# Macaron layer on one core: the first job's key and query heads projected between the feed-forward positions, the last pair's tokens handed on tile by tile, four scale buffers

## The chip, the core and the metric

The kernel runs on one core of a Trainium2 chip. The metric is the device time of one execution in microseconds. Engines are named as in the profile: PE (TensorE, matmul), DVE (VectorE), ACT (ScalarE), POOL (GpSimd), SP (SyncE, which here issues all DMAs).

## The reference, cut to what matters

One transformer layer in "macaron" form on 8 sequences of 256 tokens with 512 features:

```python
x = x + 0.5 * ffn(layernorm(x))     # base product + top-2 of 28 low-rank adapters
x = x + attn(layernorm(x))          # 32 query heads, 8 key/value heads, head size 128
x = x + 0.5 * ffn(layernorm(x))     # the same weights again

# attn: weights are 4-bit codes with one scale per 128 input rows
w = (codes - 8) * repeat(scales, 128)
q, k, v = x @ wq, x @ wk, x @ wv    # q and k rotated (rope), causal softmax
out = softmax(q k^T / sqrt(128) + mask) v ; return out @ wo
# ffn: logits = x gate^T; top 2, softmax; out = x base^T + sum_e g_e (x A_e^T) B_e
```

## The kernel before, in words

All tokens stay in SBUF in `x`, 16 tiles of 128 tokens. A float32 product is made of two or three passes with operands split into a high and a low part: ACT writes the high part (`split_hi`, L547), DVE the low one (`split_lo`, L753).

**Feed-forward positions.** Phase 0 (the first feed-forward) runs over eight pairs of tiles, one pair a position, p = 0 to 7 (`ffn_position`). In a position PE makes the gate and adapter products (`gate_lora`, into bank `ge_ps`), transposes the next pair's tokens, makes the base product into `y_ps`, transposes the gated adapter features `hg` just ahead of the base product's last step (L400; this waits for DVE's chain of small gate operations, L757 to L799), then transposes the previous pair's normalised tokens `xh2` (L358) and makes the adapter output product. The previous pair is then handed on: ACT and DVE copy its transposed tokens from PSUM to `xT_hi` and `xT_lo` (`hand_on`), from which the attention projections are made. In each position DVE also updates `x` (L831), takes statistics (L719), and computes the inverse square root in small steps (`variances`, L727, and `root_steps`, L733 to L748), interleaved with the gates' steps (`in_turn`).

**Attention.** A job is one key/value head with two sequences (a "duo"): 32 jobs, two items a job, 64 items. Each job needs six units: key K, four query heads Q to Q+3, value V. A unit (`unit`) is four chunks of two 512-column products on PE, each in a PSUM bank. ACT evicts the first chunk with its scale (`first_chunk`, L623), DVE adds the other three (`chunks`, L867). Key and query units are then rotated: SP copies swapped halves to `swap` by DMA (`swap_halves`, L316 and L317), POOL makes three operations (`rotate`, L998, L999, L1002), in the order of the units. Item i has three places a, b and c for units of the next job (`units_of`), and one more unit, the key of the job after, stands in c of an odd item. In an item come scores (L460), softmax (ACT L630, L640), transposes of the probabilities (L467, L474), the value product and the output projection (`out_project`), whose result DVE adds to `x`.

**Between the two.** After position 7, PE makes units K, Q, Q+1 of job 0, waits for the last pair's normalised tokens, transposes them, and makes Q+2, Q+3, V and the next job's K. Then come the scores of item 0. The output weights of the first group (`ready("o", 0, h)`: DVE dequantises in `scl`, L878, ACT makes the high part, POOL the low one, L1009) are prepared for all four heads ahead of item 0 on ACT and DVE.

**What sets the order.** Each engine's order is written out by hand; semaphores tie them together. SP's queue is in order too: `piece` loads 256 KB of codes (`raw`, three slots) and, for output weights, 256 KB of scales (`scl`, two slots) and waits until the slot's earlier piece is used, and whatever stands behind it in SP's queue waits with it:

```python
for u in range(UNITS):
    piece("q", 0, u)
piece("o", 0, 0)
for r in FIRST_ROPED:
    swap_halves(r)
```

In the last group of jobs the pieces loaded are those of the second feed-forward's weights (`LAST_READY`, L297), in items 57 to 60. PSUM banks of units go round a ring of three (`bank_of`, `bank_free`).

Of the kernel before, what the change touches and what calls it, by code (L numbers as in the profile page):

```python
# [2 lines left out]

# [38 lines left out]
FW = DC * (D + EW) + 2 * D  # L42
FPIECES = -(-FW // W)
F_BASE = [c * (D + EW) for c in range(DC)]
F_IN = [c * (D + EW) + D for c in range(DC)]
F_LORA = [DC * (D + EW) + c * D for c in range(2)]
# [17 lines left out]

def fill_order():


    order = [(n, c) for n in FIRST_UNITS for c in range(DC)]
    for i in range(ITEMS):
        for k, n in enumerate(units_of(i)):  # L70
# [4 lines left out]
    return order  # L75


FILLS = fill_order()
FILL = {x: k for k, x in enumerate(FILLS)}
# [19 lines left out]
RAWS, SCLS, SWAPS = 3, 2, 2  # L99


def build(nc, x_in, qkv_codes, o_codes, o_scales, qkv_scales, f_weights, cos_q, sin_q, cos_k, sin_k,
          mask_in, ident_in, iota_in, out):
    with ExitStack() as ctx:
# [61 lines left out]
        hg = q_flat[:, 2 * D:2 * D + 2 * ER]  # L166
        xh2 = q_flat[:, 4 * D:6 * D]
# [9 lines left out]
        ge_ps, ht_ps = ps[:, 1024:1536], ps[:, 1536:2048]  # L177
        p_ps = [ge_ps, ht_ps, ps[:, 3584:4096]]
        xt_ps, xt2_ps = ps[:, 2048:3072], ps[:, 3072:4096]
# [60 lines left out]
        def bank_of(f):  # L240
            return p_ps[f % 3]

        def bank_free(eng, f):

            if f < 3:
                return
            n, c = FILLS[f - 3]
            if n is None:
                eng.wait_ge(vl_done, c + 1)
            elif c == 0:  # L250
                eng.wait_ge(ev0_done, n + 1)
            else:
                eng.wait_ge(ev_done, 3 * n + c)

# [23 lines left out]
        def _(sp):  # L278
# [70 lines left out]
        def _(pe):  # L349
# [28 lines left out]
            def ffn_position(phase, p):  # L378
# [16 lines left out]
                for t in range(2):  # L395
                    for c in range(DC):
                        if (t, c) == ((1, DC - 1) if phase == 0 else (1, DC // 2)):
                            pe.wait_ge(hg_done, n)
                            for k in range(4):
                                mm = pe.transpose(ht_ps[0:KC, k * P:(k + 1) * P], hg[:, k * KC:(k + 1) * KC], ident[:, :])  # L400
                            mm.then_inc(ht_done, 1)
                        mm = split_product(y_ps[t], tokens(phase, t, c), weights(phase, F_BASE[c], D), c == 0, False)
# [16 lines left out]
                mm.then_inc(ffn_done, 1)  # L419

# [4 lines left out]
            def unit(n):  # L425
# [4 lines left out]
                if g == 0:  # L430
                    pe.wait_ge(xT_done, 2 * duo + 2)
                for c in range(DC):
                    f = FILL[n, c]
                    bank_free(pe, f)
                    pe.matmul(bank_of(f), codes[:, u, c, :], xT_hi[:, duo, c, :], start=True, stop=False,  # L435
                              skip_group_check=True)
                    pe.matmul(bank_of(f), codes[:, u, c, :], xT_lo[:, duo, c, :], start=False, stop=True,  # L437
                              skip_group_check=True).then_inc(p_done, 1)

            def value_transposes(j):  # L440
                f = FILL[None, j]
                pe.wait_ge(ev_done, 3 * (UNITS * j + V) + 3)
                bank_free(pe, f)
                for k in range(2 * HALVES):
                    mm = pe.transpose(bank_of(f)[:, k * P:(k + 1) * P], vT[:, k * P:(k + 1) * P], ident[:, :])  # L445
                mm.then_inc(vt_done, 1)

            def scores(i, t):
                j, s = divmod(i, 2)
                pe.wait_ge(rope_done, ROPED * (j + 1))  # L450
                if t == 0:
# [628 lines left out]
```

## Time and profile before

| | us |
|---|---|
| median of 3 runs | 1436.84 (1433.29 to 1439.39) |
| profiled execution, its time | 1434.23 |
| its span, first to last instruction | 1432.4 |
| PE busy | 1370.0 (96%) |
| DVE busy | 1128.6 (79%) |
| ACT busy | 875.8 (61%) |
| POOL busy | 663.5 (46%) |

The mean granted clock of PE is 0.988 of full speed. Busy shares are means over the whole span; the stages differ, which the rows below show by stretch. A row of a timeline gives start and duration in us, the engine, the line, the operation, output and inputs, and in brackets how long the engine was idle ahead of it and what ended that. An "x8" behind a row means eight instructions in that time.

### The profile page before, as it was taken

What the parts mean: (1) busy time and instruction counts of PE and PEld (TensorE: products, weight loads), DVE (VectorE), ACT (ScalarE), POOL (GpSimd) and SP (SyncE); (2) the same over time, 40 slices, a digit from 0 to 9 for tenths busy, and PEclk for the clock granted to TensorE, in tenths of its full rate; (3) what the DMA queues carried; (4) which work ended last, traced back from release to release, by engine and by line L of the source; (5) the groups of instructions that cost most, each with busy time, mean ns of one, the idle gap of its engine ahead of it and who ended that gap; (6) DMA issues with size and microseconds to landing.
All of it is one profiled execution on the core that took longest, in us unless ns stands there. A gap on an engine that the chain in (4) does not pass through costs nothing.

```text
span 1432.4 us, 20495 instructions
## 1 busy us (share of the span) xinstructions
PE 1370.0 (96%) x6784; PEld 1100.3 (77%) x6784; DVE 1128.6 (79%) x2030; ACT 875.8 (61%) x2328; POOL 663.5 (46%) x524
## 2 busy tenths in 40 slices
PE   6996599999999999999999999999999999998998
PEld 5885477777777777777777777777777777777887
DVE  6677578888888888888888888888888888876664
ACT  5663366666666666666666666666666666666351
POOL 0002455555655565556555655565556555660000
PEclk9999799999999999999999999999999999999999
DMA  6000222212221222122212222222222222220011
GB/s 227 16 16 23 66 67 74 75 37 67 74 74 38 67 74 69 43 65 69 73 46 63 65 72 53 55 66 73 56 51 66 72 59 53 67 52 1 30 45 45
DMA packets 49578, 85.99 MB, mean 60 GB/s; under 512 B 7617, under 2 KB 8513, under 8 KB 49473
## 3 DMA queue, kind: packets, MB, share of 16 engines
q1 hardware_dynamic: 49472, 84.68, 22.0%
q8 instruction: 55, 0.90, 0.3%
q14 instruction: 51, 0.41, 0.1%
HBM read 38.52 MB, written 4.19 MB: 30 GB/s over the span
## 4 chain that ended last, share of the span: by engine, by line
PE 83%; DVE 7%; ACT 4%; POOL 2%; DMA 2%; issue 1%; SPq 0%; DVEq 0%; POOLq 0%; ACTq 0%
PE ps L352 14%; PE ps L354 14%; PE ps L353 14%; PE ps L460 12%; PE ps L435 11%; PE ps L437 10%; PE ps L474 3%; DVE qT L867 3%; PE ps L467 2%; ACT qT L623 2%; PE ps L445 1%; PE ps L358 1%; DMA swap<-qT 1%; DVE bn L719 1%; POOL swap L999 1%
## 5 line engine op out<-in xcount | busy, mean ns | idle before, releaser
L867 DVE SCALAR_TENSOR_TENSOR qT<-ps,qks,qT 128x512 f32<-128x512 f32 x384 | 287.8, 750 | 79.2 <-ACT qT L623 51.4
L435 PE MATMUL ps<-xT_hi,codes 128*128 128x512 f32 x768 | 328.9, 428 | 10.0 <-ACT qT L623 8.4
L437 PE MATMUL ps<-xT_lo,codes 128*128 128x512 f32 x768 | 302.5, 394 | 0.0
L998 POOL TENSOR_TENSOR qT<-qT,cosq 128x512 f32<-128x512 f32 x128 | 165.1, 1290 | 268.5 <-DMA swap<-qT 268.4
L630 ACT ACTIVATE probs<-ps,nmax 128x128 f32<-128x128 f32 (+1 forms) x512 | 207.9, 422 | 102.5 <-DVE nmax L894 102.5
L352 PE MATMUL ps<-w_hi,oT_hi 128*128 128x512 f32 (+1 forms) x544 | 228.7, 420 | 0.9 <-DVE oT_lo L753 0.9
L547 ACT ACTIVATE oT_hi<-ps 128x512 fp32r<-128x512 f32 (+1 forms) x144 | 86.0, 597 | 226.2 <-PE ps L354 187.0
L435 PEld LDWEIGHTS ps<-xT_hi,codes 128*128 128x128 f32 x768 | 145.1, 189 | 94.7 <-ACT qT L623 45.0
L354 PE MATMUL ps<-w_lo,oT_hi 128*128 128x512 f32 (+1 forms) x544 | 213.1, 392 | 0.0
L353 PE MATMUL ps<-w_hi,oT_lo 128*128 128x512 f32 (+1 forms) x544 | 212.4, 390 | 0.0
L460 PE MATMUL ps<-kT,qT 128*128 128x128 f32 (+1 forms) x1024 | 194.4, 333 | 9.2 <-POOL qT L1002 9.1
L640 ACT ACTIVATE probs<-probs,rinv 128x128 f32<-128x128 f32 (+1 forms) x512 | 194.6, 462 | 9.2 <-DVE rinv L898 9.2
L460 PEld LDWEIGHTS ps<-kT,qT 128*128 128x128 f32 x1024 | 163.6, 193 | 40.5 <-POOL qT L1002 16.5
L998 POOL TENSOR_TENSOR kT<-kT,cosk 128x512 f32<-128x512 f32 x32 | 41.3, 1291 | 330.4 <-DMA swap<-kT 330.4
L753 DVE TENSOR_TENSOR oT_lo<-ps,oT_hi 128x512 fp32r<-128x512 f32 (+1 forms) x144 | 98.8, 686 | 96.1 <-ACT oT_hi L547 96.1
L1002 POOL TENSOR_TENSOR qT<-qT,swap 128x512 f32<-128x512 f32 x128 | 165.4, 1292 | 18.7 <-POOL swap L999 0.4
L999 POOL TENSOR_TENSOR swap<-swap,sinq 128x512 f32<-128x512 f32 x128 | 165.5, 1293 | 0.0
L437 PEld LDWEIGHTS ps<-xT_lo,codes 128*128 128x128 f32 x768 | 145.7, 190 | 20.2
L753 DVE TENSOR_TENSOR pT_lo<-ps,pT_hi 128x512 fp32r<-128x512 f32 (+1 forms) x200 | 134.7, 704 | 5.8 <-ACT pT_hi L547 3.3
L623 ACT ACTIVATE qT<-ps,qks 128x512 f32<-128x512 f32 x128 | 88.2, 689 | 80.7 <-PE ps L437 80.7
L894 DVE TENSOR_REDUCE nmax<-ps 128x4 f32<-128x512 f32 (+1 forms) x128 | 122.6, 958 | 4.4
L547 ACT ACTIVATE pT_hi<-ps 128x512 fp32r<-128x512 f32 (+1 forms) x200 | 115.3, 612 | 17.5 <-PE ps L467 15.6
(95 smaller groups left out, 2424.4 us busy)
## 6 DMA issues: line engine op xcount, KB each, us to landing
swap<-qT SPq DMA_DIRECT2D x256, 128.0 KB, 2.3
raw<-qkv_codes SPq DMA_DIRECT2D x48, 256.0 KB, 3.0
raw<-o_codes SPq DMA_DIRECT2D x32, 256.0 KB, 2.9
scl<-o_scales SPq DMA_DIRECT2D x32, 256.0 KB, 3.5
swap<-kT SPq DMA_DIRECT2D x64, 128.0 KB, 2.3
out<-x SPq DMA_DIRECT2D x8, 512.0 KB, 2.8
x<-x_in SPq DMA_DIRECT2D x1, 2560.0 KB, 13.2
qT<-f_weights SPq DMA_DIRECT2D x8, 256.0 KB, 6.0
```

Source lines behind the costliest of these rows:

```text
L352: pe.matmul(to, a_hi, b_hi, start=first, stop=False, skip_group_check=True)
L353: pe.matmul(to, a_lo, b_hi, start=False, stop=False, skip_group_check=True)
L354: return pe.matmul(to, a_hi, b_lo, start=False, stop=last, skip_group_check=True)
L435: pe.matmul(bank_of(f), codes[:, u, c, :], xT_hi[:, duo, c, :], start=True, stop=False, skip_group_check=True)
L437: pe.matmul(bank_of(f), codes[:, u, c, :], xT_lo[:, duo, c, :], start=False, stop=True, skip_group_check=True).then_inc(p_done, 1)
L460: mm = pe.matmul(s_ps[:, at:at + w], qT[:, j & 1, h, s * S + t * P:s * S + (t + 1) * P], kT[:, j & 1, s * S:s * S + w], start=True, stop=T ...
L547: act.activation(to, src, ACT.Copy).then_inc(done, 1)
L630: mm = act.activation(probs[:, at:at + w], s_ps[:, at:at + w], ACT.Exp, bias=nmax[:, t, h:h + 1], accum_out=rsum[:, t, h:h + 1])
L640: mm = act.activation(probs[:, at:at + w], probs[:, at:at + w], ACT.Copy, scale=rinv[:, t, h:h + 1])
L753: dve.tensor_tensor(to, src, f32(hi), ALU.subtract).then_inc(done, 1)
L867: dve.scalar_tensor_tensor(out=to, in0=bank_of(FILL[n, c]), scalar=scale_of(n, c), in1=to, op0=ALU.mult, op1=ALU.add).then_inc(ev_done, 1)
L998: pool.tensor_tensor(q, q, cos[:, :].unsqueeze(1).to_broadcast([P, 2, S]), ALU.mult).then_inc(cosm_done, 1)
```

## The change

Units K to Q+3 of job 0 are made between the feed-forward positions: K behind position 3, Q and Q+1 behind 4, Q+2 behind 5, Q+3 behind 6 (`EARLY`). Behind position 7 come V, the next job's K and now also its Q (`FIRST`). Thus every unit of the items stands one place earlier, and item 61 has one unit only. Early units use the banks of gates (`GE`) and of adapter features (`HT`) and one further bank twice (`RING`); PE waits ahead of writing the gate and adapter banks until an early unit's chunk in them is evicted (`early_read`).

The hand-on goes tile by tile through one bank. The second tile's transposes stand behind the adapter output product and wait for the first tile's low part. The last pair's two tiles are transposed into `y_ps` behind the scores of item 0 and handed on within item 0.

The gate and adapter columns of the weights fill the first two of eight pieces, which are loaded ahead of the second pair of tokens; the base columns follow. `hg` and `xh2` lie in other buffers. There are four scale buffers; three output pieces are loaded ahead of the first swaps and prepared ahead of item 0, the fourth within item 0. The conversions of the next group's codes in items 4 and 5 of a group are divided 2 and 3.

```diff
@@ units and banks
     if i % 2 == 0:
-        n = [UNITS * j + Q, UNITS * j + Q + 1, UNITS * j + Q + 2]
+        n = [UNITS * j + Q + 1, UNITS * j + Q + 2, UNITS * j + Q + 3]
     else:
-        n = [UNITS * j + Q + 3, UNITS * j + V, UNITS * (j + 1) + K]
+        n = [UNITS * j + V, UNITS * (j + 1) + K, UNITS * (j + 1) + Q]
...
-FIRST_UNITS = list(range(UNITS + 1))
+EARLY = {3: [K], 4: [Q, Q + 1], 5: [Q + 2], 6: [Q + 3]}
+FIRST = [V, UNITS + K, UNITS + Q]
+GE, HT, RING = 2, 3, 7
...
+    for p in sorted(EARLY):
+        for n in EARLY[p]:
+            for c, bank in enumerate((RING, GE, HT, RING)):
+                put((n, c), bank)
+    ring = itertools.cycle((HT, RING, GE))
...
-READY = {1: [("o", 0)], 2: [("o", 1)], 3: [("o", 2)], 4: [("q", 1), ("q", 0), ("q", 2)],
-         5: [("q", 3), ("q", 4)], 6: [("q", 5), ("o", 3)]}
+READY = {1: [("o", 0)], 2: [("o", 1)], 3: [("o", 2)], 4: [("q", 0), ("q", 1)],
+         5: [("q", 2), ("q", 3), ("q", 4)], 6: [("q", 5), ("o", 3)]}
...
-RAWS, SCLS, SWAPS = 3, 2, 2
+RAWS, SCLS, SWAPS = 3, 4, 2
...
-        hg = q_flat[:, 2 * D:2 * D + 2 * ER]
-        xh2 = q_flat[:, 4 * D:6 * D]
+        hg = vT[:, 0:2 * ER]
+        xh2 = qT[:, 1, 1:3, :].rearrange("p h t -> p (h t)")
@@ SP
             load_x(0, 1, x_in_pair[0])
             load(first_in, (ident[:], ident_in), (iota[:], iota_in))
+            for f in range(2):
+                sp.dma_start(q_flat[:, f * W:(f + 1) * W], f_weights[f]).then_inc(f_in[f], 16)
             load_x(1, 1, x_in_pair[1])
-            for f in range(FPIECES):
+            for f in range(2, FPIECES):
...
-            piece("o", 0, 0)
+            for h in range(RAWS):
+                piece("o", 0, h)
             for r in FIRST_ROPED:
                 swap_halves(r)
-            for h in range(1, REP):
+            for h in range(RAWS, REP):
                 piece("o", 0, h)
@@ PE
+            def early_read(phase, p, c):
+                if phase == 0 and p in EARLY:
+                    pe.wait_ge(ev_done, 3 * EARLY[p][-1] + c)
             def gate_lora(phase, p):
                 pe.wait_ge(fxl_done, p + phase * PAIRS + 1)
+                early_read(phase, p - 1, 1)
...
                     if p > 1:
-                        pe.wait_ge(xT_done, p - 1)
-                    transposes(xt2_ps, xh2).then_inc(xt2_done, 1)
+                        handed(pe, 2 * p - 3)
+                    tile_transposes(xt2_ps, 0)
...
                 mm.then_inc(ffn_done, 1)
+                if phase == 0 and not first:
+                    handed(pe, 2 * p - 2)
+                    tile_transposes(xt2_ps, 1)
...
             for p in range(PAIRS):
                 ffn_position(0, p)
-            pe.wait_ge(xT_done, PAIRS - 1)
-            for n in FIRST_UNITS[:3]:
+                for n in EARLY.get(p, []):
+                    unit(n)
+            for n in FIRST:
                 unit(n)
-            pe.wait_ge(xh2_done, PAIRS)
-            transposes(xt_ps, xh[0]).then_inc(xt2_done, 1)
-            for n in FIRST_UNITS[3:]:
-                unit(n)
-            pe.wait_ge(xT_done, PAIRS)
             for t in range(HALVES):
                 scores(0, t)
+            pe.wait_ge(xh2_done, PAIRS)
+            pe.wait_ge(upd_done, PAIRS)
+            for t in range(2):
+                tile_transposes(y_ps[t], t)
@@ ACT, in a position
+                if behind and not last:
+                    hand_on(2 * p - 2, xt2_ps)
                 if ahead:
                     norm(p + 2, xh[phase], 0, xh_done)
-                if behind:
-                    hand_on(p - 1, xt_ps if last else xt2_ps)
+                if behind and not last:
+                    hand_on(2 * p - 1, xt2_ps)
@@ ACT, in an item
                 exps(i, 0, range(REP))
+                if i == 0:
+                    for t in range(2):
+                        hand_on(2 * PAIRS - 2 + t, y_ps[t])
@@ ACT, in order
                 if p < UNITS:
                     ready("q", 0, p)
-            act.wait_ge(const_in, 16 * NDMA_CONST)
-            for n in FIRST_UNITS[:3]:
+                if p == min(EARLY):
+                    act.wait_ge(const_in, 16 * NDMA_CONST)
+                for n in EARLY.get(p, []):
+                    first_chunk(n)
+            for n in FIRST[:1]:
                 first_chunk(n)
             ffn_position(0, PAIRS)
-            for n in FIRST_UNITS[3:]:
+            for n in FIRST[1:]:
                 first_chunk(n)
-            for h in range(REP):
+            for h in range(RAWS):
                 ready("o", 0, h)
@@ DVE, in a position
                     variances(c, lo, hi)
+                if phase == 0 and last:
+                    for f in FIRST[:1]:
+                        chunks(f)
@@ DVE, in order
                 ffn_position(0, p)
-            dve.wait_ge(const_in, 16 * NDMA_CONST)
-            for n in FIRST_UNITS[:3]:
+                if p == min(EARLY):
+                    dve.wait_ge(const_in, 16 * NDMA_CONST)
+                for n in EARLY.get(p, []):
+                    chunks(n)
+                if p == PAIRS - 2:
+                    for h in range(RAWS):
+                        dequant("o", 0, h)
+            ffn_position(0, PAIRS)
+            for n in FIRST[1:]:
                 chunks(n)
...
```

## Rows read from the trace of the kernel before

**Rows 1.** the span in 40 equal slices, from the page of the profile: tenths of busy PE

```profile
PE   6996599999999999999999999999999999998998
```

**Rows 2.** stretches; columns: stretch, us, busy per engine (instructions), PEclk, DMA share, GB/s

```profile
110.00:120.00 10.00, 10.00 (x57) 8.61 (x56) 8.49 (x31) 5.26 (x7) 0.00 (x0) 1.00 0.01 2
...
160.00:170.00 10.00, 7.13 (x22) 5.80 (x22) 1.42 (x1) 0.63 (x1) 8.04 (x7) 0.66 0.43 124
...
1140.00:1160.00 20.00, 19.79 (x100) 15.68 (x99) 16.31 (x26) 13.33 (x38) 8.64 (x7) 1.00 0.31 79
...
1248.00:1264.00 16.00, 12.46 (x53) 9.67 (x52) 9.19 (x15) 6.19 (x23) 10.06 (x8) 0.89 0.18 50
```

**Rows 3.** timeline of PE: the transposes that follow positions 3, 6 and 7

```profile
67.20 1.03 PE L358 MATMUL ps<-ident,qT 128*128 128x128 f32 x8
...
108.67 1.04 PE L358 MATMUL ps<-ident,qT 128*128 128x128 f32 x8
...
121.25 1.03 PE L358 MATMUL ps<-ident,qT 128*128 128x128 f32 x8
```

**Rows 4.** timeline of ACT, DVE and SP behind position 3

```profile
68.32 1.51 ACT L556 ACTIVATE probs<-x,nmr,rstd 128x512 f32<-128x512 f32 x2
...
69.73 1.01 ACT L547 ACTIVATE xT_hi<-ps 128x1024 fp32r<-128x1024 f32 x1
...
70.64 0.62 ACT L605 ACTIVATE codes<-raw 128x512 fp32r<-128x512 int32 x1
...
71.28 0.33 SPq L299 DMA_DIRECT2D raw<-o_codes  x1
...
70.77 1.22 DVE L753 TENSOR_TENSOR xT_lo<-ps,xT_hi 128x1024 fp32r<-128x1024 f32 x1 [1.09 <-ACT xT_hi L547]
...
71.91 1.28 DVE L719 BATCH_NORM_STATS2 bn<-x 128x6 f32<-128x512 f32 x2
...
79.27 0.69 DVE L799 TENSOR_TENSOR qT<-ps,gate 128x224 f32<-128x224 f32 x2
```

**Rows 5.** timeline of one projection unit (key, job 0) through PE, ACT, DVE, SP and POOL

```profile
125.04 0.40 PE L435 MATMUL ps<-xT_hi,codes 128*128 128x512 f32 x1
...
125.77 0.69 ACT L623 ACTIVATE kT<-ps,qks 128x512 f32<-128x512 f32 x1 [2.42 <-PE ps L437]
...
126.61 2.47 DVE L867 SCALAR_TENSOR_TENSOR kT<-ps,qks,kT 128x512 f32<-128x512 f32 x3 [2.00 <-PE ps L437]
...
129.11 0.52 SPq L316 DMA_DIRECT2D swap<-kT  x1
...
132.10 1.27 POOL L998 TENSOR_TENSOR kT<-kT,cosk 128x512 f32<-128x512 f32 x1 [131.66 <-DMA swap<-kT]
```

**Rows 6.** timeline of DVE and POOL: small DVE operations without and beside POOL

```profile
78.33 0.15 DVE L742 TENSOR_SCALAR ln_t<-ln_s 128x4 f32<-128x4 f32 x1
...
138.70 1.18 DVE L742 TENSOR_SCALAR ln_t<-ln_s 128x2 f32<-128x2 f32 x1
...
138.60 1.26 POOL L1002 TENSOR_TENSOR qT<-qT,swap 128x512 f32<-128x512 f32 x1
...
170.81 0.69 DVE L878 SCALAR_TENSOR_TENSOR scl<-raw,scl 128x512 f32<-128x512 int32 x1 [6.08 <-DMA scl<-o_scales]
...
378.21 1.32 DVE L878 SCALAR_TENSOR_TENSOR scl<-raw,scl 128x512 f32<-128x512 int32 x1
```

**Rows 7.** timeline of PE and ACT up to the exponentials of item 0

```profile
143.92 1.97 PE L358 MATMUL ps<-ident,probs 128*128 128x128 f32 x8 [11.15 <-ACT probs L556]
...
174.71 0.37 ACT L630 ACTIVATE probs<-ps,nmax 128x128 f32<-128x128 f32 x1
```

**Rows 8.** timeline of SP, POOL and PE late in the attention

```profile
1243.90 0.47 SPq L316 DMA_DIRECT2D swap<-qT  x1
...
1248.39 1.28 POOL L998 TENSOR_TENSOR qT<-qT,cosq 128x512 f32<-128x512 f32 x1 [3.71 <-DMA swap<-qT]
...
1252.35 1.25 PE L460 MATMUL ps<-kT,qT 128*128 128x128 f32 x8 [3.32 <-POOL qT L1002]
```

More of the change, by code:

```diff
@@ L2 @@
 from contextlib import ExitStack
+import itertools
 import numpy as np
@@ L40 @@
 ROPED = 5
[L42 to L46, printed above, removed]
+F_IN = [c * EW for c in range(DC)]
+F_BASE = [2 * W + c * D for c in range(DC)]
+F_LORA = [2 * W + (DC + c) * D for c in range(2)]
+FW = 2 * W + (DC + 2) * D
+FPIECES = FW // W
 GO = REP * D
@@ L55, in units_of, with bank_plan, put @@
     if i % 2 == 0:
-        n = [UNITS * j + Q, UNITS * j + Q + 1, UNITS * j + Q + 2]
+        n = [UNITS * j + Q + 1, UNITS * j + Q + 2, UNITS * j + Q + 3]
     else:
-        n = [UNITS * j + Q + 3, UNITS * j + V, UNITS * (j + 1) + K]
+        n = [UNITS * j + V, UNITS * (j + 1) + K, UNITS * (j + 1) + Q]
     return [x if x < UNITS * JOBS else None for x in n]
-FIRST_UNITS = list(range(UNITS + 1))
-def fill_order():
-    order = [(n, c) for n in FIRST_UNITS for c in range(DC)]
+EARLY = {3: [K], 4: [Q, Q + 1], 5: [Q + 2], 6: [Q + 3]}
+FIRST = [V, UNITS + K, UNITS + Q]
+FIRST_UNITS = [n for p in sorted(EARLY) for n in EARLY[p]] + FIRST
+assert FIRST_UNITS == list(range(UNITS + 2))
+GE, HT, RING = 2, 3, 7
+def bank_plan():
+    plan, last, before = {}, {}, {}
+    def put(x, bank):
+        plan[x], before[x] = bank, last.get(bank)
+        last[bank] = x
+    for p in sorted(EARLY):
[3 more added lines that the diff above has]
+    ring = itertools.cycle((HT, RING, GE))
+    order = [(n, c) for n in FIRST for c in range(DC)]
     for i in range(ITEMS):
@@ L74, in fill_order @@
                 order.append((None, i // 2))
-    return order
-FILLS = fill_order()
-FILL = {x: k for k, x in enumerate(FILLS)}
-READY = {1: [("o", 0)], 2: [("o", 1)], 3: [("o", 2)], 4: [("q", 1), ("q", 0), ("q", 2)],
-         5: [("q", 3), ("q", 4)], 6: [("q", 5), ("o", 3)]}
+    for x in order:
+        put(x, next(ring))
+    return plan, before
+BANK, BEFORE = bank_plan()
+READY = {1: [("o", 0)], 2: [("o", 1)], 3: [("o", 2)], 4: [("q", 0), ("q", 1)],
+         5: [("q", 2), ("q", 3), ("q", 4)], 6: [("q", 5), ("o", 3)]}
 LAST_READY = {1: [0, 1], 2: [2, 3], 3: [4, 5], 4: [6, 7]}
@@ L398, in ffn_position @@
                             pe.wait_ge(hg_done, n)
+                            early_read(phase, p - 1, 2)
                             for k in range(4):
@@ L401, in ffn_position @@
                             mm.then_inc(ht_done, 1)
+                        if phase == 0 and first and t == 0:
+                            pe.wait_ge(wl_done, (F_BASE[c] + D) // W)
                         mm = split_product(y_ps[t], tokens(phase, t, c), weights(phase, F_BASE[c], D), c == 0, False)
@@ L419, in ffn_position, with tile_transposes @@
                 mm.then_inc(ffn_done, 1)
+                if phase == 0 and not first:
+                    handed(pe, 2 * p - 2)
+                    tile_transposes(xt2_ps, 1)
+            def tile_transposes(to, t):
+                for k in range(DC):
+                    mm = pe.transpose(to[:, k * P:(k + 1) * P], xh2[:, t * D + k * P:t * D + (k + 1) * P], ident[:, :])
+                mm.then_inc(xt2_done, 1)
             def first_transposes(phase):
@@ L481, in values @@
                     pe.wait_ge(acc_done[t], i)
+                else:
+                    handed(pe, 2 * PAIRS - 2 + t)
                 for kc in range(t + 1):
@@ L579, in ffn_position @@
                 if behind:
-                    norm(p - 1, xh[0] if last else xh2, 2, xh2_done)
+                    act.wait_ge(xt2_done, 2 * p - 2)
+                    norm(p - 1, xh2, 2, xh2_done)
                 if not last:
@@ L620, in first_chunk @@
             def first_chunk(n):
-                f = FILL[n, 0]
                 act.wait_ge(p_done, DC * n + 1)
-                act.activation(features(n), bank_of(f), ACT.Copy, scale=scale_of(n, 0)).then_inc(ev0_done, 1)
+                act.activation(features(n), bank_of((n, 0)), ACT.Copy, scale=scale_of(n, 0)).then_inc(ev0_done, 1)
             def exps(i, t, heads):
@@ L663, in item @@
                 normalise(i, 1, range(2, REP))
+                if i == 0:
+                    for h in range(RAWS, REP):
+                        ready("o", 0, h)
                 for piece in ready_in(i):
@@ L849, in ffn_position @@
                         split_lo(fx_lo[phase], xt_ps, fx_hi[phase], fxl_done)
-                if behind:
-                    hand_on(p - 1, xt_ps if last else xt2_ps)
+                if behind and not last:
+                    for t in range(2):
+                        hand_on(2 * p - 2 + t, xt2_ps)
             def ffn_lo(f):
@@ L912, in item @@
                 inverse(i, 0)
+                if i == 0:
+                    for t in range(2):
+                        hand_on(2 * PAIRS - 2 + t, y_ps[t])
                 if a is not None:
@@ L917, in item @@
                 inverse(i, 1)
+                if i == 0:
+                    for h in range(RAWS, REP):
+                        dequant("o", 0, h)
                 for kind, g, k in ready_in(i):
@@ L1019, in _ @@
                 rotate(r)
-            for h in range(REP):
+            for h in range(RAWS):
                 ready_lo("o", 0, h)
             for i in range(ITEMS):
+                if i == 0:
+                    for h in range(RAWS, REP):
+                        ready_lo("o", 0, h)
                 for r in roped_of(i):
```

79 lines of the change are left out of this document (39 added, 40 removed).

## The prediction, made before the changed kernel ran

> **What bounds the kernel now.** I read the page first. Its 40 slices show TensorE (PE) at nine tenths or more almost throughout, with one hole in the fourth and fifth slice and smaller ones at the start and near the end [rows 1]. The stretches then tell what the plateaus are: in the middle of the attention PE is busy 19.79 of 20 us, so nothing can be won there without taking work off PE. Late in the feed-forward positions it is 10.00 of 10, but at 160 to 170 us it is 7.13 of 10, at a mean granted clock of 0.66 [rows 2]. The timeline of PE gives the marks that I count from: "M" is the start of the eight transposes that follow a position's base product, at 67.20 (M3), 108.67 (M6) and 121.25 (M7) [rows 3]. From M7 to the first exponential of item 0 at 174.71 the kernel takes 53.5 us, though PE has little to do; the longest wait in it is 11.15 us before 143.92 [rows 7]. This is what the change attacks. The second reading is the timeline of ACT, DVE and SP in one position [rows 4]: a position before the last two lasts 14.0 us because the order is closed through DVE, not through PE: ACT's normalisation at M+1.1, its hand-on at M+2.5 (1.01 us), DVE's hand-on at M+3.6 (1.22 us), then the statistics at M+4.7 and the gates, whose product ends at 79.96, M+12.8. So whatever delays DVE behind M delays the next M by the same time. The last reading is near the end, where PE waits on a rotation [rows 8].
>
> **Start of the kernel.** Gate and adapter columns now stand in the first two weight pieces, which are loaded ahead of the second token pair. PE's first gate products lose some waits for pieces, while the second pair's statistics come a little later. The first of these products cannot start before the first pair's tokens are split, and that is on neither of the moved transfers. I take 0, with bounds of -1 and +1.
>
> **The hand-on in tiles, positions 1 and 2.** The second tile's transposes now come after the adapter products, which end about M+3.8, so ACT can take that tile only at about M+4.3 instead of being through with both at M+3.5. A tile costs ACT about half of 1.01 us and DVE about half of 1.22 us, each with a small start of its own: ACT to M+4.9, DVE to M+5.6 instead of M+4.8, so some 0.85 later [rows 4]. Two positions: **+1.7**.
>
> **One unit behind position 3.** A unit takes 0.73 us from PE's first product to ACT, 0.7 on ACT, and three DVE operations of 0.82 us spacing, 2.47 in all [rows 5]. Behind the second tile ACT still converts a piece of codes (0.62) and then evicts the first chunk at M+5.5 to M+6.2; DVE's three end at M+8.7, and only then do the next statistics start, instead of at M+4.7: **+3.9**. PE's 1.9 us for the unit and its wait for the gate bank end earlier than that, so PE doesn't set it.
>
> **Two units behind position 4.** The first and the last chunk of a unit share one bank here, and so does the next unit's first. That one waits for the last DVE eviction of the unit before, then 0.73 to ACT, 0.7 on ACT, 2.47 on DVE: 3.9 more. **+7.9** with the rounding.
>
> **Behind position 5, and the queue.** Without anything else the unit costs +3.2 here: 3.9 less 0.7 that DVE had in hand, an estimate from PE being the full engine in this stretch [rows 2]. But SP's queue decides when rotations run. The first three pieces of the output weights now stand ahead of the first swap, and the third of them waits for the sixth codes to be converted, which ACT does behind position 5; the first of them waited for the fourth codes in the same manner and was issued just behind that conversion, 71.28 after 70.64 plus 0.62 [rows 4]. So the rotations of all units of positions 3 to 5 start behind position 5. A swap normally takes 3.0 us from issue to GpSimd (POOL) [rows 5]; late in the kernel, with a 256 KB load ahead of it, 4.5 [rows 8]. With 512 KB ahead, POOL starts at about M5+11.5 and works four rotations of three operations of 1.27 us each: 15.2 us without a pause, across the small operations of position 6.
>
> These operations wait for POOL. The same tensor_scalar takes 0.15 us alone and 1.18 beside a POOL operation, and ends as that one ends; an operation of the output weights takes 0.69 alone and 1.32 beside POOL [rows 6]. Position 6 has 13 small operations that read SBUF alone (six of the square root's chain, seven of the gates'), 12 of them after POOL's start. In the rows about 3.5 pass per rotation of 3.8 us. The gate product would end at M5+26.1 instead of M5+15.6: +10.5. Bounds: 0, if the rotations miss the chain, and 15.2, all of POOL's time. I stand near the count, since before the change the square root's chain of the last position was slowed the same way.
> The Trainium skill (SBUF — State Buffer, Who interferes with whom) says that a DVE instruction with two SBUF inputs, or a copy, cast or tensor_scalar in a two-port mode, and a GpSimd instruction that reads SBUF exclude each other for the whole instruction. The rows show it for the square root's chain and for dequantisation only; by these alone the lock would cost six operations, about 5.3 us, by the page all thirteen. This trace agrees where it can be seen (1.18 against 0.15 us).
> PE then has a hole of more than 8 us, and after such holes it runs slow: at 160 to 170 us, behind one of 5 us, the mean clock was 0.66 [rows 2]. For the few products up to M6 this is +1.0. Sum for position 6: 3.2 + 10.5 + 1.0 = **+14.7**.
>
> **Behind position 6.** The fourth query unit, and three dequantisations of 0.69 us [rows 6] that DVE now does ahead of the position's update: chunks end at M6+7.9, dequantisation at M6+9.9, gates' product at M6+16.5: +5.2 against the PE-bound 12.6 us of before. One rotation still meets the chain (+1.2), and the slow clock delays the adapter products and with them the second tile (+1.5). **+7.9**.
>
> The sum to M7: 1.7 + 3.9 + 7.9 + 14.7 + 7.9 = 36.1, so M7 lies at 157.4.
>
> **From M7 to the exponentials.** Now value unit, next key and next query stand here alone, and the scores need no rotation that isn't long done. ACT and DVE: second tile to M7+5.6, update, statistics and variances to 8.5, value chunks to 11.0, square root's chain, this time without POOL, to 12.2, ACT's normalisation (1.5) to 13.7, key chunks to 16.9, query chunks, after PE at low clock, to 20.2, then the row maximum of the first tile, 1.4: exponentials at M7+22.5. Before it was 53.5: **-31.0**. What goes: the wait of 11.15 us, the scores' wait for rotations, and DVE's waits for output scales, one of which was 6.08 us [rows 6, 7]; three of four pieces are in before. Four scale buffers serve this and nothing later, since the rest isn't bound by it.
>
> **Item 0** takes over two tiles' hand-on (ACT 1.2, DVE 1.4) and one output piece; some lies under PE: **+1.5**, bounds 0 and 3.
>
> **Steady items.** The units keep their number and their PE time; each only moves one place forward. PE is full [rows 2]: 0, bounds -2 and +2.
>
> **Near the end.** A swap issued at 1243.90 behind feed-forward weight pieces reaches POOL at 1248.39, and PE waits 3.32 us for the last rotation before the scores, at 1252.35 [rows 8]; then the clock falls: a mean of 0.89 over 16 us is some 3.5 us at half speed, or 1.8 us lost [rows 2]. With each unit one place earlier, that query's swap is ahead of these pieces: **-5.0**. And item 61 has one unit less; it costs PE 1.9 us, of which I take **-1.5**, as items without units keep waits of their own.
>
> **Sum**: 0 + 36.1 - 31.0 + 1.5 - 5.0 - 1.5 = +0.1. The profiled execution took 1434.23 us with a span of 1432.4; forecast 1434. The median of the runs shown is 1436.84, 0.2% above it. About 0.5%, 7 us, is what a measurement can tell from no change.
>
> **Rivals.**
> 1. **The lock bites less.** If rotations miss the gates' chain (a queue that lets them go earlier or later, or gate operations that don't wait), 10.5 + 1.0 + 1.2 + 1.5 = 14.2 go: 1420. If only the six operations seen in the rows wait, half of it: 1427. For it: no row shows a gate operation beside POOL. Against it: these read SBUF alone like the others. Chance of 1420 to 1427: 0.33.
> 2. **Slower: half clock between the positions.** Each handover with a unit leaves PE idle some 2 us, twice in position 4. If that is enough for the clock to fall, each of the five units is followed by some 3.5 to 4 us at half speed, as near the end [rows 2], +1.9 each: +9.5, 1444. It decides once PE's holes there reach the 3.32 us after which the late scores ran slow [rows 8]. Against it: no row shows the clock falling behind a hole of 2 us. Chance 0.13.
> 3. **The change doesn't shorten the start of the attention**, since item 0's key chunks or the output weights' last piece (ready only within item 0) hold item 1: +8 at most, 1442. Against it: POOL would be through some 5 us before PE asks. Chance 0.05.
> The forecast, within 7 us of before: 0.49; its own range is 1428 to 1441.
>
> Faster by over 0.5%: rival 1 to the end beyond 7 us, 0.32. Slower: rival 2 and part of 3, 0.14. Same: 0.54. Range: from rival 1's far end to rival 2's, 1418 to 1444.
>
> **What will show it.** DVE's small operations at 1.2 us in position 6 and a PE hole of 8 us ahead of its gate transposes; if that hole is under 3 us, rival 1 holds. M7 at about 157; if at 143, rival 1. Exponentials of item 0 22 us behind M7. No wait of PE for POOL near 1250. A granted clock below 0.9 in positions 4 and 5 would mean rival 2. The forecast is wrong above all if the period of steady items changes by more than 0.1 us, as there are 57 of them.

## The result, and the profile after

The changed kernel takes 1419.43 us (median of 4 runs, 1417.53 to 1420.33) against 1436.99 us before: ratio 0.9878, interval 0.9854 to 0.9902. It is 1.2% faster, 17.6 us, where the prediction had put the least that can be told from no change at 7 us. The forecast was 1434, no change that can be measured; the range of 1418 to 1444 held the time, near its lower end. The profiled execution took 1420.14 us with a span of 1418.3, so 14.1 less than the 1434.23 and 1432.4 of before.

The 40 slices of the page after, which answer to [rows 1]: the hole of the fourth and fifth slice is nearly filled.

```profile
PE   6987799999999999999999999999999999998998
```

Three stretches of the kernel after (columns as in [rows 2]): ahead of, within and far behind position 6.

```profile
110.00:120.00 10.00, 9.22 (x55) 7.65 (x56) 6.90 (x10) 5.38 (x8) 0.09 (x1) 1.00 0.32 105
120.00:135.00 15.00, 8.83 (x37) 7.16 (x36) 11.95 (x29) 5.15 (x8) 14.43 (x12) 0.77 0.15 35
1235.00:1260.00 25.00, 24.79 (x125) 19.89 (x124) 20.45 (x33) 18.11 (x51) 14.80 (x13) 1.00 0.24 64
```

PE is idle for 6 of 15 us at 120 to 135 us, at a mean clock of 0.77, while POOL is busy almost throughout. Near 1250, where [rows 2] had a clock of 0.89, it is full.

The marks, from the timelines of PE and ACT, which answer to [rows 3] and [rows 7]: M3, M5, the feature transposes of position 6 with the wait ahead of them, M6, M7, and the first exponential of item 0.

```profile
69.42 0.60 PE L465 MATMUL ps<-ident,qT 128*128 128x128 f32 x4
...
109.29 0.60 PE L465 MATMUL ps<-ident,qT 128*128 128x128 f32 x4
...
131.24 1.10 PE L437 MATMUL ps<-ident,vT 128*112 128x128 f32 x4 [6.17 <-DVE vT L859]
...
133.42 1.05 PE L465 MATMUL ps<-ident,qT 128*128 128x128 f32 x4
...
152.66 0.60 PE L465 MATMUL ps<-ident,qT 128*128 128x128 f32 x4
...
174.45 0.37 ACT L681 ACTIVATE probs<-ps,nmax 128x128 f32<-128x128 f32 x1 [2.28 <-DVE nmax L954]
```

With them and the marks not shown, the 14.1 us can be followed stretch by stretch. "Item n" is the start of the transposes of item n's probabilities.

| stretch | before | after | difference | forecast |
|---|---|---|---|---|
| start to M3 | 67.20 | 69.42 | +2.2 | +1.7 |
| M3 to M4 (one unit) | 14.00 | 17.89 | +3.9 | +3.9 |
| M4 to M5 (two units) | 14.00 | 21.98 | +8.0 | +7.9 |
| M5 to M6 (rotations pile up) | 13.47 | 24.13 | +10.7 | +14.7 |
| M6 to M7 | 12.58 | 19.24 | +6.7 | +7.9 |
| M7 to the exponentials | 53.46 | 21.79 | -31.7 | -31.0 |
| exponentials to item 1 | 25.48 | 28.32 | +2.8 | +1.5 |
| item 1 to item 59 | 1044.70 | 1036.45 | -8.3 | 0 |
| item 59 to item 60 | 23.44 | 18.31 | -5.1 | -5.0 |
| item 60 to item 61 | 17.48 | 15.44 | -2.0 | -1.5 |
| item 61 to the end | 146.6 | 145.3 | -1.3 | 0 |

The pile is plain in the timelines of SP, POOL and DVE (answering to [rows 4, 6]): SP issues the third output piece at 114.82 and only behind it the key's swap; POOL starts 4.2 us later and works nearly 16 us without a pause, the first 10.6 us of it until the last small operation of position 6 has ended.

```profile
114.82 0.33 SPq L326 DMA_DIRECT2D raw<-o_codes  x1
...
115.67 0.52 SPq L343 DMA_DIRECT2D swap<-kT  x1
...
119.91 1.28 POOL L1066 TENSOR_TENSOR kT<-kT,cosk 128x512 f32<-128x512 f32 x1 [119.47 <-DMA swap<-kT]
...
126.52 1.26 POOL L1070 TENSOR_TENSOR qT<-qT,swap 128x512 f32<-128x512 f32 x1
...
125.17 1.21 DVE L796 TENSOR_TENSOR ln_t<-ln_r 128x2 f32<-128x2 f32 x1
...
126.31 0.16 DVE L840 TENSOR_SCALAR den<-egap 128x2 f32<-128x2 f32 x1
...
126.62 1.18 DVE L802 TENSOR_SCALAR ln_t<-ln_s 128x2 f32<-128x2 f32 x1
```

A tensor_tensor (L796) takes 1.21 us, the tensor_scalar of the square root's chain (L802) 1.18, as that one did beside POOL before. But the tensor_scalar between them (L840) passes in 0.16, since it comes just as one POOL operation ends. Of the 13 operations that the prediction counted (reciprocals, maxima and index searches are not among them, and none of these waited), eight waited, two of these only in part (0.49 and 0.77 us), and five passed.

The biggest difference to the forecast is in the steady items. PE's weight load for the scores of a new job, before, with its wait, and the starts of items 1 and 59:

```profile
1177.15 0.97 PEld L460 LDWEIGHTS ps<-kT,qT 128*128 128x128 f32 x8 [0.52 <-POOL qT L1002]
...
200.19 0.60 PE L467 MATMUL ps<-ident,probs 128*128 128x128 f32 x4
...
1244.89 0.60 PE L467 MATMUL ps<-ident,probs 128*128 128x128 f32 x4
```

and after:

```profile
1171.56 1.08 PEld L508 LDWEIGHTS ps<-kT,qT 128*128 128x128 f32 x8
...
202.77 0.60 PE L515 MATMUL ps<-ident,probs 128*128 128x128 f32 x4
...
1239.22 0.60 PE L515 MATMUL ps<-ident,probs 128*128 128x128 f32 x4
...
1243.21 1.05 PE L508 MATMUL ps<-kT,qT 128*128 128x128 f32 x8
...
1257.53 0.60 PE L515 MATMUL ps<-ident,probs 128*128 128x128 f32 x4
```

Before, at every change of job the scores found the last query's rotation unfinished: the wait of 0.52 us stands at the weight load, not at the matmul, which shows none, and in the view of waits it was the row of L460 on POOL, 31 times, 16.5 us in all. One of the 31 is the wait near the end (3.75 us at the weight load, 3.32 at the matmul, [rows 8]); the other 30 are short, 0.23 to 0.88 us and mostly 0.4. After, no row of this kind is left. The last three rows also show the end of the 3.32 us wait of [rows 8]: from item 59 at 1239.22 to item 60 at 1257.53 are 18.3 us, and the scores at 1243.21 wait for nothing.

### The profile page after: what moved, and what is told of

It is laid out like the page before. It is cut to its first block, busy times and chain, and to the rows that moved or that the text cites. A ratio compares the mean times of both kernels' runs of the same rounds, so it can differ in the third digit from the quotient of the medians.

```text
span 1418.3 us, 20529 instructions
## 1 busy us (share of the span) xinstructions
PE 1362.8 (96%) x6784; PEld 1101.6 (78%) x6784; DVE 1135.0 (80%) x2038; ACT 876.3 (62%) x2336; POOL 663.4 (47%) x524
## 4 chain that ended last, share of the span: by engine, by line
PE 87%; DVE 8%; ACT 3%; issue 1%; DMA 0%; SPq 0%; DVEq 0%; ACTq 0%
PE ps L382 15%; PE ps L384 14%; PE ps L383 14%; PE ps L482 12%; PE ps L508 12%; PE ps L483 11%; PE ps L522 4%; DVE qT L927 2%; PE ps L515 2%; ACT qT L674 2%; PE ps L491 1%; DVE bn L779 1%; PE ps L388 1%; PE ps L437 1%; DVE x L887 1%
## 5 line engine op out<-in xcount | busy, mean ns | idle before, releaser
L508 PE MATMUL ps<-kT,qT 128*128 128x128 f32 (+1 forms) x1024 | 188.5, 327 | 0.0
```

The costliest lines, as they stand in the source:

```text
L508: mm = pe.matmul(s_ps[:, at:at + w], qT[:, j & 1, h, s * S + t * P:s * S + (t + 1) * P], kT[:, j & 1, s * S:s * S + w], start=True, stop=T ...
```

## The experiments

Ratios are to the kernel before, with their intervals. The changed kernel has 0.9878 (0.9854 to 0.9902). Stretches and marks come from one profiled execution of each kernel.

**The order of the units alone.** In the kernel before, only the places of the units:

```diff
-        n = [UNITS * j + Q, UNITS * j + Q + 1, UNITS * j + Q + 2]
+        n = [UNITS * j + Q + 1, UNITS * j + Q + 2, UNITS * j + Q + 3]
...
-        n = [UNITS * j + Q + 3, UNITS * j + V, UNITS * (j + 1) + K]
+        n = [UNITS * j + V, UNITS * (j + 1) + K, UNITS * (j + 1) + Q]
...
-FIRST_UNITS = list(range(UNITS + 1))
+FIRST_UNITS = list(range(UNITS + 2))
```

(with the matching order of the codes' conversions). 

> The kernel before with one part of the change alone: every unit of the items one place earlier (the next job's query stands with V and K in the odd items, and as an eighth unit ahead of item 0). Nothing moves between the positions. Theory 'order': the steady items gain some 8 us, because the job's last query is rotated before the scores ask for it (odd-to-even steps of 18.3 instead of 18.5 us), the late wait of PE for a rotation goes (-5) and item 61 loses a unit (-2); the eighth unit costs 2.5 ahead of item 0. Sum -12 to -13 us, ratio 0.991 to 0.992. Theory 'joint': the steady items gain nothing by the order, only the end gains 7: -4 to -5 us, ratio 0.997.

Measured: 1424.71 us, ratio 0.9911 (0.9889 to 0.9932), as "order" had it. Timeline of PE, items 1, 59 and 60:

```profile
205.01 0.60 PE L467 MATMUL ps<-ident,probs 128*128 128x128 f32 x4
...
1241.36 0.60 PE L467 MATMUL ps<-ident,probs 128*128 128x128 f32 x4
...
1259.63 0.60 PE L467 MATMUL ps<-ident,probs 128*128 128x128 f32 x4
```

Items 1 to 59 take 1036.35 us against 1044.70, with nothing changed in the positions, and no weight load waits for a rotation any more.

**All but the order.** The reverse, in the changed kernel:

```diff
-FIRST = [V, UNITS + K, UNITS + Q]
+FIRST = [V, UNITS + K]
```

with `units_of` and the conversions as before. 

> The changed kernel with the items' units back in their old places, and seven instead of eight units ahead of item 0. All that moves between the positions, the tiles, the banks, the loads and the scale buffers stay as changed. Theory 'order': this loses the steady gain and that of the end, and keeps the joint, which by the trace is worth +31.4 - 31.7 + 2.8 = +2.5, less 2.5 for the unit that it no longer has ahead of item 0: within 3 us of before, ratio 0.998 to 1.002. Theory 'joint': it keeps most of the gain, -10 us, ratio 0.993. In the trace the step from the probabilities' transposes of an odd item to those of the next even one is 18.5 us again under 'order'.

Measured: 1433.39 us, ratio 0.9976 (0.9962 to 0.9991). Items 1 to 59 take 1045.18 us again, and the weight loads wait 31 times for a rotation, 16.7 us in all:

```profile
199.04 0.60 PE L515 MATMUL ps<-ident,probs 128*128 128x128 f32 x4
...
1244.22 0.60 PE L515 MATMUL ps<-ident,probs 128*128 128x128 f32 x4
```

So the order holds two thirds or more of the gain. All the rest, the move between the positions, the tiles and the scale buffers together, is worth some 3 us without the order and some 5 us on top of it (1424.71 to 1419.43).

**All swaps behind position 7.** In the changed kernel, SP waits ahead of the first swap:

```diff
+            sp.wait_ge(ht_done, 8)
             for r in FIRST_ROPED:
                 swap_halves(r)
```

> The changed kernel, and SP waits for the adapter features' transposes of position 7 before the first swap, so that no rotation runs within the positions. If POOL's lock on the small operations of DVE is what stretches position 6, the step M5 to M6 falls from 24.1 to 16 us and M6 to M7 from 19.2 to 17.5, PE's hole of 6.2 us ahead of position 6's feature transposes goes, and these operations take 0.15 us again. Rival: position 6 is long because the unit's evictions delay DVE, then M5 to M6 stays above 22. The rotations (19 us) then lie behind M7 and delay the scores of item 0 and the last square root's chain: the exponentials come at M7+25 to +27 instead of +21.8. Total -3 to -6 us against the changed kernel, 1414 to 1417.

Measured: 1411.84 us, ratio 0.9827 (0.9805 to 0.9849), clear of the changed kernel and some 2 us better than expected. M5 and M6, the same tensor_scalar in position 6, one operation of the last square root's chain beside POOL, and the exponentials:

```profile
109.30 0.60 PE L466 MATMUL ps<-ident,qT 128*128 128x128 f32 x4
...
126.04 0.60 PE L466 MATMUL ps<-ident,qT 128*128 128x128 f32 x4
...
122.96 0.15 DVE L803 TENSOR_SCALAR ln_t<-ln_s 128x2 f32<-128x2 f32 x1
...
156.96 1.17 DVE L806 TENSOR_TENSOR rstd<-ln_r,ln_t 128x2 f32<-128x2 f32 x1
...
168.58 0.37 ACT L682 ACTIVATE probs<-ps,nmax 128x128 f32<-128x128 f32 x1 [1.33 <-DVE nmax L955]
```

M5 to M6 is 16.7 instead of 24.1 us, and the operation takes 0.15 us; M6 to M7 is 17.8 instead of 19.2. The price of the lock, with the slow clock behind it, is thus 7.4 + 1.4 = 8.8 us in the two positions. In position 6 it divides into 6.3 us by which the feature transposes come later (M5+21.9 instead of M5+15.6) and 1.0 us that PE then takes longer to M6 (2.18 instead of 1.14). What is left there, 16.7 against 13.5 us before, is the unit's own 3.3. A part of the gain comes back behind M7, where the lock now meets the last chain (1.17 us) and the exponentials come at M7+24.7. From them to item 1 it takes 26.1 instead of 28.3 us, which is the 2 us not expected; they are taken up under "Dequantisation later".

**Swaps at once.** The changed kernel with the five early units' swaps ahead of the output pieces in SP's queue:

```diff
+            for r in FIRST_ROPED[:5]:
+                swap_halves(r)
             for h in range(RAWS):
                 piece("o", 0, h)
-            for r in FIRST_ROPED:
+            for r in FIRST_ROPED[5:]:
                 swap_halves(r)
```

> The changed kernel with the five early units' swaps ahead of the output weights' pieces in SP's queue, so that each rotation runs right behind its unit. If the queue alone piles four rotations into position 6, each of the positions 4, 5, 6 and 7 now meets one or two rotations (3.8 us each) instead: M5 to M6 falls by 5 to 7 us, M3 to M4 stays, M4 to M5 and the following grow by 1 to 3 each; total within 3 us of the changed kernel. The output pieces come later (behind the fourth query's swap) and may delay the dequantisation of position 6 by up to 4 us, up to +4 on the total. Rival: the lock costs the same wherever it falls, total unchanged within 1 us.

Measured: 1425.5 us, ratio 0.9921 (0.9899 to 0.9944), 6 us slower than the changed kernel. M3 to M4 grew by 1.4 us, against the expectation, M4 to M5 by 1.8, and M5 to M6 fell by 5.4, as expected. But M6 to M7 grew by 8.6, beyond what was expected: the pieces now stood behind the fourth query's swap, and DVE waited for the first one in the middle of position 7.

```profile
144.91 1.27 DVE L940 SCALAR_TENSOR_TENSOR scl<-raw,scl 128x512 f32<-128x512 int32 x1 [6.10 <-DMA scl<-o_scales]
```

The run therefore does not price the lock by itself; it shows that the pieces must stay early as long as the three dequantisations stand ahead of position 7's chain on DVE.

**Four scale buffers alone**, in the kernel before:

```diff
-RAWS, SCLS, SWAPS = 3, 2, 2
+RAWS, SCLS, SWAPS = 3, 4, 2
```

> The kernel before with four scale buffers instead of two, and nothing else. In the trace of before, DVE waits 10.7 us for output scales between 159 and 172, since each load waits for the low part of an earlier head on POOL, and the exponentials of item 0 come at 174.7. Theory 'scales on the path': they come at 169 to 171, -4 to -5 us, ratio 0.997. Rival: the scores (PE to 167.3) and what follows them set the exponentials anyway, and the wait is hidden: within 1 us of before.

Measured: 1433.28 us, ratio 0.9983 (0.9969 to 0.9997). DVE still waits 4.48 us for a piece, as the loads stand behind the swaps, and the exponentials come at 172.78, which is M7+50.1 instead of M7+53.5:

```profile
165.18 1.04 DVE L878 SCALAR_TENSOR_TENSOR scl<-raw,scl 128x512 f32<-128x512 int32 x1 [4.48 <-DMA scl<-o_scales]
...
172.78 0.37 ACT L630 ACTIVATE probs<-ps,nmax 128x128 f32<-128x128 f32 x1
```

Of these 3.4 us item 0 gives 2.0 back (27.4 us instead of 25.5 from the exponentials to item 1, at a mean clock of 0.81 instead of 0.87), so about half of what was expected is left.

**Order and scales together**, in the kernel before. 

> The kernel before with the order of units (one place earlier) and four scale buffers, but with no projection between the positions and no hand-on in tiles. Theory 'order and scales': the sum of both alone, -12 and -4 to -5, so 1419 to 1421, as fast as the changed kernel, and the move between the positions is worth nothing as made. Rival 'the move pays': it stays at the 1424 of the order alone, and the changed kernel is 4 to 5 us faster.

Measured: 1420.14 us, ratio 0.9887 (0.9863 to 0.9911): as fast as the changed kernel, within what can be told. Two parts of the change, of a few lines, do all that the whole does. The projections between the positions and the tiles add nothing that these runs can tell, as made.

**One unit behind each position.**

```diff
-EARLY = {3: [K], 4: [Q, Q + 1], 5: [Q + 2], 6: [Q + 3]}
-FIRST = [V, UNITS + K, UNITS + Q]
+EARLY = {3: [K], 4: [Q], 5: [Q + 1], 6: [Q + 2]}
+FIRST = [Q + 3, V, UNITS + K, UNITS + Q]
```

> The changed kernel with one unit behind each of the positions 3 to 6 (key and three queries), the fourth query behind position 7. The second unit behind position 4 waits for the first one's last chunk in the shared bank and costs 3.9 to 4.1 us there, while behind position 7 a unit costs DVE's 2.5. Theory: M4 to M5 falls from 22.0 to 18; position 6 meets three rotations instead of four, -2 to -3; the exponentials come 2.5 later behind M7, which is bounded by the fourth query's rotation too. Total -3 to -5 us against the changed kernel, 1415. Rival: the last rotation (M7+18 at the earliest) holds the scores and eats the gain: within 1 us of the changed kernel.

Measured: 1416.79 us, ratio 0.9863 (0.984 to 0.9886), 2.6 below the changed kernel's median, not clear of it by the intervals. M4 to M5 is 17.9 us as expected, but M5 to M6 stays at 24.0: three rotations cover the chain as well as four. The exponentials come at M7+24.5, 2.7 later, and from them to item 1 it takes 26.0 instead of 28.3 us.

**Dequantisation later.** The three lines of `dequant` moved from behind position 6 to behind `ffn_position(0, PAIRS)` on DVE. 

> The changed kernel with the three dequantisations of output weights moved from behind position 6 to behind position 8's square root on DVE, where DVE waits 2.2 us for ACT's first key chunk. If they lie on the path in position 7, the step M6 to M7 falls from 19.2 to 17.4 and the exponentials stay at M7+21.8: -1.9 us, 1417.5. Rival: POOL's rotation of the fourth query then meets more of position 7's small operations, and up to 1.3 us come back.

Measured: 1416.2 us, ratio 0.9861 (0.9838 to 0.9883), 3.2 below the changed kernel's median, again not clear of it. M6 to M7 fell by 0.6 only, from 19.2 to 18.7; the exponentials come at M7+21.1, and from them to item 1 it takes 26.2 instead of 28.3 us. That stretch goes with the granted clock. Here it is in the changed kernel and then in this run (columns as in [rows 2]):

```profile
174.45:202.77 28.32, 25.41 (x115) 19.43 (x113) 23.25 (x35) 20.17 (x62) 22.24 (x18) 0.94 0.25 68
...
173.79:199.94 26.15, 23.47 (x114) 17.81 (x111) 22.73 (x35) 20.01 (x62) 22.91 (x18) 1.00 0.31 79
```

The same holds for the other variants of the changed kernel with its order of units: 28.2 to 28.4 us at a clock of 0.94 ("swaps at once", "pairs handed on whole") and 26.0 to 26.2 at 1.00 (the four others). At the lower clock PE is busy 25.4 instead of 23.5 us in the stretch. Some 2 us of what this run, the last one and "all swaps behind position 7" gain in their traces thus go with the clock in item 0, and were not won in the stretch that was changed. Why the clock falls there in some kernels and not in others stays open.

**Each swap in a gap.** In the changed kernel SP holds each early unit's swap until the next position's feature transposes, by which DVE's chain is over:

```diff
-            for h in range(RAWS):
-                piece("o", 0, h)
-            for r in FIRST_ROPED:
-                swap_halves(r)
+            for h, (n, rs) in enumerate(((5, [0]), (6, [1, 2]), (7, [3]), (8, FIRST_ROPED[4:]))):
+                if h < RAWS:
+                    piece("o", 0, h)
+                sp.wait_ge(ht_done, n)
+                for r in rs:
+                    swap_halves(r)
```

> The changed kernel with each early unit's swap held by SP until the adapter features' transposes of the next position, so that each rotation lies in the gap between two chains of small operations; output pieces one by one between them. Theory 'the lock alone stretches position 6': M5 to M6 is 16.7 us as with all swaps behind position 7, M6 to M7 17.8, and unlike there the scores and the last square root's chain meet no rotation, so the exponentials come at M7+21.8 or earlier: 1409 to 1410, -10 against the changed kernel. Rival: half the time of position 6 was the clock and the evictions, then the gain against the changed kernel stays under 8 us as with all swaps behind position 7.

Measured: 1408.75 us, ratio 0.98 (0.9783 to 0.9818), clear of the changed kernel, as "the lock alone" had it. M5, M6 and the exponentials (M7+21.2):

```profile
108.97 0.60 PE L467 MATMUL ps<-ident,qT 128*128 128x128 f32 x4
...
125.71 0.60 PE L467 MATMUL ps<-ident,qT 128*128 128x128 f32 x4
...
164.71 0.37 ACT L683 ACTIVATE probs<-ps,nmax 128x128 f32<-128x128 f32 x1 [1.18 <-DVE nmax L956]
```

Six lines of SP's queue win some 11 us, 2 of them in item 0 with the clock (1.00); positions 4 and 5, where the evictions alone delay DVE, stay at 17.9 and 22.0 us.

**Pairs handed on whole, dequantisation later.** On top of the last run, with its swaps in the gaps: `hand_on` by pairs in positions 1 to 7, through two banks, each unit waiting for the hand-on:

```diff
-                    tile_transposes(xt2_ps, 0)
+                    early_read(phase, p - 1, 3)
+                    transposes(xt2_ps, xh2).then_inc(xt2_done, 1)
...
+                if p in EARLY:
+                    handed(pe, 2 * p - 1)
                 for n in EARLY.get(p, []):
                     unit(n)
```

> The same with two more parts undone: the pairs of positions 1 to 7 are handed on whole again, in two banks (a unit then waits for the hand-on, since it shares one of the banks), and the three dequantisations stand behind position 8 as in the earlier run. Theory: each position from 1 on is 0.8 to 0.9 us shorter (14.0 instead of 14.9 where no unit follows), seven times, -5 to -6; dequantisation -2 to -3. 1401 to 1403. Rival: with units behind them the positions are closed through ACT's first chunk, which comes no earlier than before, so only positions 1 and 2 gain and the sum is 1405 to 1407.

Measured: 1406.52 us, ratio 0.9791 (0.9774 to 0.9807), the rival's value. M1 to M2 is 14.0 us again, where tiles made it 14.9:

```profile
39.06 1.03 PE L390 MATMUL ps<-ident,qT 128*128 128x128 f32 x8
...
53.06 1.03 PE L390 MATMUL ps<-ident,qT 128*128 128x128 f32 x8
```

With units behind them, positions gained nothing: 18.2, 22.3 and 17.0 us instead of 17.9, 22.0 and 16.7. So the tiles cost 0.9 us where no unit follows, and save 0.3 where one does. (These three are compared with the last run's.) M6 to M7 is 15.6 instead of 17.8; the tiles and the dequantisations are both gone from it, and the run doesn't tell them apart.

**The same with one unit each.** 

> The same with one unit behind each of the positions 3 to 6 and the fourth query behind position 7. Behind position 4 a unit costs 4 us and behind position 7 2.5 on DVE, so another -1.5 us if the fourth query's rotation, which cannot end before M7+18, does not hold the scores. Rival: it does, and the kernel is as fast as the last one or 1 to 3 us slower.

Measured: 1402.11 us, ratio 0.9757 (0.9741 to 0.9774): the fastest kernel of this study, 2.4% below before and 4.4 us below the last run, where 1.5 had been expected. M3, M4, M5, M7 and the exponentials:

```profile
66.66 1.03 PE L390 MATMUL ps<-ident,qT 128*128 128x128 f32 x8
...
84.85 1.03 PE L390 MATMUL ps<-ident,qT 128*128 128x128 f32 x8
...
102.97 1.03 PE L390 MATMUL ps<-ident,qT 128*128 128x128 f32 x8
...
135.52 1.04 PE L390 MATMUL ps<-ident,qT 128*128 128x128 f32 x8
...
158.34 0.37 ACT L688 ACTIVATE probs<-ps,nmax 128x128 f32<-128x128 f32 x1 [1.07 <-DVE nmax L968]
```

M4 to M5 is 18.1 instead of 22.3 us, and with the rotations out of the way the fourth query's unit costs 2.6 behind M7: M7+22.8. The two together are the 1.5 us. Another 2.2 us lie between the exponentials and item 1 (26.0 instead of 28.2), at a clock of 1.00 instead of 0.94.

## Why the prediction was right in part, and where it was wrong

- **Bottleneck and order of the argument: right.** The positions are closed through DVE. Units behind positions 3 and 4 cost 3.9 and 8.0 us, where 3.9 and 7.9 had been worked out; without the rotations those behind 5 and 6 cost 3.3 and 5.2, where 3.2 and 5.2 had been.
- **The queue: right.** The swaps started behind position 5, at 115.67, behind the third output piece. POOL started at M5+10.6, forecast 11.5.
- **The lock: right in kind, too large.** "13 small operations that read SBUF alone", "about 3.5 pass per rotation", +10.5 and +1.0 for the clock. The run with all swaps behind position 7 measures 6.3 and 1.0, and 1.4 instead of 2.7 for the two terms of position 7. So the clock's term was right and the lock's was the one mis-sized. The mistake is in the count: an operation that waits ends together with POOL's, and in the moment in which POOL's next one starts, one more short one often passes; over the stretch five of 13 did. The Trainium skill (SBUF — State Buffer, Who interferes with whom) names casts, where they run in a two-port mode, and operations with two SBUF inputs among those that contend for the pair of ports shared with GpSimd. This trace agrees for the gate operations too, which no row of before showed: in position 6 of the changed kernel the cast (L831) took 1.08 us and the comparison of two SBUF inputs (L834) 1.32, against 0.17 and 0.28 with the rotations elsewhere. Rival 1 in its form "only the six" is thus refuted, and its other form (rotations miss the chain) did not occur.
- **From M7 on, near the end: right.** -31.7 for -31.0; -5.1 for -5.0; -2.0 for -1.5. Item 0 costs 2.8 instead of 1.5, near its upper bound of 3; in the variants in which the clock stayed at 1.00 in it, it cost 0.5 to 0.7.
- **Rival 2, the half clock between the positions: its condition came in part, its price did not.** The prediction held against it that no row shows the clock falling behind a hole of 2 us. In the changed kernel PE is idle for 1.94 us between the two units behind position 4, and just behind that, from 97.4 to 100.8 us, the granted clock is at the lower of its two levels, 0.50 (the second line has the columns of [rows 2]):

```profile
96.11 0.47 PE L482 MATMUL ps<-xT_hi,codes 128*128 128x512 f32 x1 [1.94 <-DVE qT L927]
...
97.40:100.80 3.40, 3.40 (x15) 2.81 (x14) 2.96 (x5) 1.41 (x2) 0.00 (x0) 0.50 0.00 0
```

Yet M4 to M5 takes 21.98 us, and 22.01 in the run with the dequantisation later, where the clock is 1.00 in this stretch: DVE closes the position, and PE's slowness hides behind it.

- **"Steady items. [...] PE is full: 0, bounds -2 and +2": wrong, and the largest miss.** They gained 8.3 us. PE's busy share was read as "nothing to win", though waits on the last query's rotation, 30 of mostly 0.4 us, stood at the weight loads. One unit earlier ends them: 0.24 us in each odd-to-even step (18.51 to 18.27), 29 times, so 7.0 us, and 1.3 us in a few irregular ones. The order alone and all but the order both show it.
- The forecast's case, "no change", had 0.54, and 0.32 stood on faster. The faster result came only in part by rival 1 (the lock, 5 us with position 7) and for 8 us by a term that none of the rivals held. That the range held the time is luck: its lower end was rival 1's case, in which the rotations miss the chain, and that case did not occur. The text had named a changed period of the steady items as what would make it wrong.
- Not explained: 1.3 us from item 61 to the end. In the traces of the variants of before it took 146.5 to 148.4 us, in those of the changed kernel 143.8 to 147.4, so one execution of each can't settle it.

## What to carry to other kernels

A PE that is 99% busy can still wait at each turn of a loop: read the waits of the weight loads too, and multiply the smallest by their number (here a wait of 0.4 us cost 0.24). When work is moved into a stage that another engine closes, cost it on that engine, and ask where its followers (here POOL's rotations) will fall; holding a few DMA issues back for the gaps was worth 11 us here. Before building a large reordering, try its small parts alone.

## What the runs showed of the hardware that was not expected

A DVE operation held back by POOL does not cost one POOL operation each time: in position 6 eight of 13 waited, and 10.6 us of uninterrupted POOL work beside the chain (119.91 to the chain's end near 130.5) delayed the feature transposes by 6.3 us (M5+21.9 against M5+15.6 with the rotations elsewhere). A short wait can show at the weight load only: of the 31 changes of job before, all show one there, and 28 show none at the matmul of the same line.
